# Expert weights split in four parts, one at the end of every tile, two experts ahead

## The chip, the cores and the metric

The kernel runs on one core of a Trainium2 chip. The metric is the device time in microseconds (us) of one execution; the figure for a kernel is the median of its runs. Five engines matter: TensorE (PE in the profile; PEld is its weight load), VectorE (DVE), ScalarE (ACT), GpSimd (POOL, which issues the indirect transfers here) and SyncE (SP, which issues the weight transfers). Each has its own instruction stream and they meet by semaphores.

## The reference

Two blocks over 2048 tokens of 512 features. The first picks one of four experts by the token's id, whose three matrices are all the same context matrix of 512 x 512. The second, which the change is about, is a mixture of 32 experts of which each token takes 8:

```python
x = x + tanh(g_xattn) * block1(layernorm(x), token_ids, ctx)
# block 2, on layernorm(x) as h (2048 x 512)
weights, idx = top_k(softmax(h @ wg.T), 8); weights /= sum(weights)
# for each expert e, over the rows that chose it
y = (silu(h @ w1[e]) * (h @ v1[e])) @ w2[e]      # w1, v1: 512 x 192; w2: 192 x 512
out[token] += weight * y
x = x + tanh(g_ffn) * out
```

## The kernel before, in words

The program has three stages. Stage one does block 1, the second layer norm and the router, 19 tiles of 128 rows. Stage two, the sort, gives each of the 2048 x 8 (token, expert) pairs a place, so that every expert owns whole tiles of 128 rows; it also writes small tables per tile, among them the tile's expert, and packs them four tiles to a 32-bit word (`tile_tables`, `tile_words`, on DVE, in the middle of the sort). Stage three runs over the 148 expert tiles; `m_rounds` runs twelve of them written out and the rest in a loop over groups of four. Each engine loads, at the start of a group, the words that it needs into registers (`value_load`, L317).

Float32 precision comes from splitting each operand into a 16-bit high part and a low part (the difference), and three matmuls for each product. So the weights of an expert (2560 columns of 128 partitions: w1 and v1 as 4 x 384, w2 as 2 x 512) are split too: SP loads them into one of two staging buffers, `wst` (L353 to L357); ScalarE copies them to `wsp` as the high part (L558), DVE subtracts for the low part (L1135). `wsp` has four slots. The split is cut in five parts of 512 columns; all five of expert e + 1 are done in the first tile of expert e. A branch in each tile (L587 on ScalarE, L1181 on DVE) chooses between a tile with them and one without.

A tile t in stage three, by engine, in the order of its stream:

- POOL: gather the rows of tile t + 4 (L454), add the result rows of tile t - 3 into the output (L467).
- PE: `up` of t (L657, 12 matmuls), transposes of the rows of t + 2 (L766), `down` of t - 2 (L797 to L802), transposes of the hidden rows of t - 1 (L787).
- ACT: silu of the gate half (`sil`, L573); high part of the hidden rows (`hhl`, L578); `y_out` of t - 2 (L565 and the small copy L566). With a split: part 0 after `sil`, parts 1 and 2 after L578, parts 3 and 4 after `y_out`.
- DVE: hidden = silu x gate weight x up (L1169, which waits for `sil`); `hT_out` of t + 2 (L1142, L1147, L1152); low part of the hidden rows (L1173, L1174, which wait for L578); `hidT_out` of t - 1 (L1158). With a split: the five low parts at the end, each waiting for its high part.

Semaphores count what is done: `s_whi` the high parts, `s_wlo` the low parts, `s_win` the landed transfers (16 for each of an expert's five). An engine's stream is in order: what stands behind a wait waits too.

Of the kernel before, what the change touches and what calls it, by code (L numbers as in the profile page):

```python
# [25 lines left out]
P = 128  # L26
# [11 lines left out]
ML = MT + 4  # L38
# [9 lines left out]
WPART = 5  # L48
# [34 lines left out]
def program(nc, x, itok, ctx4, g_x, g_f, wg, w1, v1, w2, out):  # L83
# [4 lines left out]
    with ExitStack() as ctx:  # L88
# [123 lines left out]
        t_next = sb("t_next", [1, ML], I32)  # L212
        t_words = sb("t_words", [1, 4, ML // 4], I32)
        t_word = sb("t_word", [1, 2, ML // 4], I32)
# [4 lines left out]
        wsp = sb("wsp", [P, SLOTS, 2, WEXP], BF16)  # L219
# [95 lines left out]
        def m_rounds(eng, step, words=None):  # L315
            def group(t):
                word = None if words is None else eng.value_load(words[0:1, dyn(t.n // 4 if t.i is None else t.i + t.c // 4, 1)],  # L317
                                                                 min_val=0, max_val=2 ** 30 - 1)
                for k in range(4):
                    step(t.plus(k), word, k)  # L320

            n = eng.value_load(m_groups[0:1, 0:1], min_val=0, max_val=(MT - M_PEEL) // 4)
            for t in range(0, M_PEEL, 4):
                group(At(None, t))
            with eng.Fori(0, n) as i:
                group(At(i, M_PEEL, 4))
            return At(n, M_PEEL, 4)

        def field(word, k):

            return (word >> (5 * k)) & 31
# [3 lines left out]
        def _(sp):  # L335
# [27 lines left out]
            with sp.Fori(1, E // 2) as i:  # L363
# [9 lines left out]
        def _(pool):  # L373
# [104 lines left out]
            end = m_rounds(pool, m_step, t_words[:, 3])  # L478
# [10 lines left out]
        def _(act):  # L489
# [64 lines left out]
            def split_high(e, n):  # L554

                act.wait_ge(s_win, e * 80 + 80)
                at = slice(n * WP, (n + 1) * WP)
                act.activation(wsp[:, dyn(e % SLOTS, 1), 0, at], wst[:, dyn(e % 2, 1), at], ACT.Copy).then_inc(s_whi, 1)  # L558
# [9 lines left out]
            def m_step(t, word, k):  # L568
                def part(t, split):

                    act.wait_ge(s_mu, t.plus(1).n)
                    at_least(act, s_a, t.n)
                    act.activation(sil[:, :], pu[t.mod(2)][:, 0:F], ACT.Silu).then_inc(s_sil, 1)  # L573
                    split(0)

                    act.wait_ge(s_a, t.plus(1).n)
                    at_least(act, s_hx, t.plus(-1).n)
                    act.activation(hhl[:, t.mod(2), 0:F], hid[:, t.mod(2)], ACT.Copy).then_inc(s_hh, 1)  # L578
                    split(1)
                    split(2)  # L580
                    if t.i is not None or t.n >= 2:
                        y_out(t.plus(-2))
                    split(3)
                    split(4)

                e = field(word, k)
                with act.If(e):  # L587
                    part(t, lambda n: split_high(e, n))
                with act.Else():
                    part(t, lambda n: None)  # L590

            for n in range(WPART):
                split_high(0, n)
# [13 lines left out]
            end = m_rounds(act, m_step, t_words[:, 2])  # L607
# [5 lines left out]
        def _(pe):  # L613
# [155 lines left out]
            def weights_of(e):  # L769
                slot = e % SLOTS  # L770
                return lambda rows, part, at, n: wsp[0:rows, dyn(slot, 1), part, at:at + n].rearrange("p a n -> p (a n)")

            def up(t, e):
# [3 lines left out]
                pe.wait_ge(s_wlo, e * WPART + WPART)  # L777
                at_least(pe, s_a, t.plus(-1).n)
                w = weights_of(e)
# [10 lines left out]
            def down(t, e):  # L790
# [3 lines left out]
                w = weights_of(e)  # L794
# [9 lines left out]
            def m_step(t, word, k):  # L804
                up(t, field(word, k))
                transpose_h(t.plus(2))
                if t.i is not None or t.n >= 2:
                    down(t.plus(-2), field(word, (4, 5, 0, 1)[k]))
# [8 lines left out]
            end = m_rounds(pe, m_step, t_words[:, 1])  # L817
            word = pe.value_load(t_words[0:1, 1, dyn(end.i + end.c // 4, 1)], min_val=0, max_val=2 ** 30 - 1)
            down(end.plus(-2), field(word, 4))
            transpose_hid(end.plus(-1))  # L820
            down(end.plus(-1), field(word, 5))
# [3 lines left out]
        def _(dve):  # L825
# [250 lines left out]
            def tile_tables():  # L1076
# [12 lines left out]
                alone(s, dve.tensor_scalar(t_flag[:, :], t_exp[0:1, :], E - 1.5, None, ALU.is_lt))  # L1089
                alone(s, dve.tensor_tensor(t_flag[:, :], t_flag[:, :], t_first[:, :], ALU.mult))  # L1090
                alone(s, dve.scalar_tensor_tensor(t_next[:, :], t_exp[0:1, :], 1.0, t_flag[:, :], ALU.add, ALU.mult))

            def tile_words():

                for n, src in ((0, t_expi), (2, t_next), (3, t_waits[:, 0:ML])):
                    tiles4 = src[:, :].rearrange("a (g c) -> a g c", c=4)
                    alone(s, dve.tensor_copy(t_words[:, n], tiles4[:, :, 0]))
                    for c in range(1, 4):
                        alone(s, dve.tensor_single_scalar(t_word[:, 0], tiles4[:, :, c], 5 * c, ALU.logical_shift_left))
                        alone(s, dve.tensor_tensor(t_words[:, n], t_words[:, n], t_word[:, 0], ALU.bitwise_or))  # L1100

                alone(s, dve.tensor_single_scalar(t_word[:, 0], t_words[:, 0], 10, ALU.logical_shift_right))
# [109 lines left out]
```

## Time and profile before

| | us |
|---|---|
| median of 3 runs (845.94 to 850.07) | 846.76 |
| the profiled execution, its time | 846.99 |
| the profiled execution, its span from first to last instruction | 845.2 |
| PE busy, of the span | 747.0 (88%) |
| DVE, ACT, POOL busy | 573.9, 441.5, 527.0 |

The profile is one execution. Busy times are unions of an engine's instructions; register operations, branches and semaphore waits of its sequencer are not counted in them. An idle stretch is put down to what ended it, and "issue" means that nothing the profile shows was waited for. Line numbers (L1169) are those of the printed kernel.

### The profile page before, as it was taken

What the parts mean: (1) busy time and instruction counts of PE and PEld (TensorE: products, weight loads), DVE (VectorE), ACT (ScalarE), POOL (GpSimd) and SP (SyncE); (2) the same over time, 40 slices, a digit from 0 to 9 for tenths busy, and PEclk for the clock granted to TensorE, in tenths of its full rate; (3) what the DMA queues carried; (4) which work ended last, traced back from release to release, by engine and by line L of the source; (5) the groups of instructions that cost most, each with busy time, mean ns of one, the idle gap of its engine ahead of it and who ended that gap; (6) DMA issues with size and microseconds to landing.
All of it is one profiled execution on the core that took longest, in us unless ns stands there. A gap on an engine that the chain in (4) does not pass through costs nothing.

```text
span 845.2 us, 25125 instructions
## 1 busy us (share of the span) xinstructions
PE 747.0 (88%) x5315; PEld 462.2 (55%) x5409; DVE 573.9 (68%) x2049; ACT 441.5 (52%) x1116; POOL 527.0 (62%) x454
## 2 busy tenths in 40 slices
PE   5699999955677889999999999999999999999991
PEld 4456556542234555556665666656666656656650
DVE  8568888879885656676667566766667566666650
ACT  3567777746952444544455444544455455444430
POOL 1568888860013476667666676677677766767762
PEclk9899999975557999999999999999999999999996
DMA  6613322220007779989999999989999999898873
GB/s 214 201 63 103 115 102 98 107 102 14 1 12 214 166 160 230 220 201 223 232 225 208 248 217 210 208 200 246 225 210 220 235 233 209 199 247 163 152 146 50
DMA packets 84708, 144.37 MB, mean 171 GB/s; under 512 B 8864, under 2 KB 41632, under 8 KB 84672
## 3 DMA queue, kind: packets, MB, share of 16 engines
q0 software_dynamic: 38272, 97.20, 53.3%
q1 hardware_dynamic: 46400, 46.76, 17.4%
q8 instruction: 14, 0.23, 0.1%
q14 instruction: 22, 0.18, 0.1%
HBM read 94.32 MB, written 49.61 MB: 170 GB/s over the span
## 4 chain that ended last, share of the span: by engine, by line
PE 50%; issue 6%; DMA 4%; ACT 2%; DVE 1%; DVEq 1%; ACTq 1%; POOL 1%; POOLq 0%
PE bank L657 27%; PE bank L766 6%; PE bank L798 4%; DMA out_rows<-cstage,s_i 3%; PE bank L802 3%; PE bank L799 3%; PE bank L801 3%; PE bank L787 2%; PE bank L797 2%; ACT wsp L558 2%; DMA xg<-table,g_i 1%; POOL out_rows L467 1%; DVEq L317 1%; DVE wsp L1135 0%; DVE guT L1158 0%
## 5 line engine op out<-in xcount | busy, mean ns | idle before, releaser
L467 POOL DMA_INDIRECT out_rows<-cstage,s_i x148 | 240.1, 1622 | 137.5 <-ACT s_i L566 54.5
L657 PE MATMUL bank<-wsp,xT 128*128 x1776 | 315.1, 328 | 6.3 <-issue 5.5
L657 PEld LDWEIGHTS bank<-wsp,xT 128*128 128x128 f16 x1776 | 168.4, 98 | 104.5 <-issue 9.7
L454 POOL DMA_INDIRECT xg<-table,g_i x152 | 152.2, 1002 | 116.3 <-DVE g_i L1128 59.4
L1169 DVE SCALAR_TENSOR_TENSOR th<-sil,gw,bank 128x192 f32<-128x192 f32 x148 | 61.2, 413 | 188.2 <-ACT sil L573 181.2
L573 ACT ACTIVATE sil<-bank 128x192 f32<-128x192 f32 x148 | 48.3, 326 | 164.0 <-PE bank L657 159.1
L578 ACT ACTIVATE guhl<-th 128x192 bf16<-128x192 f32 x148 | 53.6, 362 | 109.5 <-DVE th L1169 109.5
L1142 DVE COPY xT<-bank 128x1024 f16<-128x1024 f16 x150 | 102.5, 684 | 9.8 <-PE bank L766 9.8
L565 ACT ACTIVATE cstage<-bank 128x512 f32<-128x512 f32 x148 | 87.1, 589 | 33.5 <-PE bank L802 33.5
L766 PE MATMUL bank<-id_h,xg 128*128 128x128 f16 x1200 | 92.6, 221 | 13.4 <-DMA xg<-table,g_i 13.4
L1135 DVE TENSOR_TENSOR wsp<-wst,wsp (+1 forms) x160 | 99.1, 684 | 0.1
L766 PEld LDWEIGHTS bank<-id_h,xg 128*128 128x128 f16 x1200 | 80.1, 99 | 34.2 <-DMA xg<-table,g_i 8.9
L558 ACT ACTIVATE wsp<-wst (+1 forms) x160 | 92.5, 618 | 1.0
L798 PE MATMUL bank<-wsp,guT 128*128 x148 | 56.3, 381 | 6.2 <-DVE guT L1158 1.8
L657 PE MATMUL bank<-CT,xT 128*128 x220 | 52.9, 388 | 4.1 <-ACT xT L526 3.7
L787 PEld LDWEIGHTS bank<-id_b,guhl 128*128 128x128 bf16 x444 | 37.3, 98 | 35.0 <-DVE guhl L1174 0.3
L1158 DVE COPY guT<-bank 128x384 bf16<-128x384 bf16 x148 | 51.8, 350 | 6.8 <-PE bank L787 6.6
L799 PE MATMUL bank<-wsp,guT 128*128 x148 | 56.3, 381 | 0.0
L801 PE MATMUL bank<-wsp,guT 128*128 x148 | 56.3, 381 | 0.0
L802 PE MATMUL bank<-wsp,guT 128*128 x148 | 56.3, 381 | 0.0
L657 PE MATMUL bank<-CT,guT 128*128 x216 | 51.7, 379 | 2.3 <-ACT guT L518 1.7
L600 ACT ACTIVATE CT<-iota_h,m_lo 128x128 f16<-128x128 f16 x152 | 44.6, 385 | 10.7 <-DVE m_lo L1051 8.8
(228 smaller groups left out, 1051.7 us busy)
## 6 DMA issues: line engine op xcount, KB each, us to landing
wst<-in_L_ffn_w SPq DMA_DIRECT2D x32, 384.0 KB
wst<-in_L_ffn_v SPq DMA_DIRECT2D x32, 384.0 KB
wst<-in_L_ffn_w SPq DMA_DIRECT2D x32, 256.0 KB
wst<-in_L_ffn_w SPq DMA_DIRECT2D x64, 128.0 KB
cstage<-in_ctx SPq DMA_DIRECT2D x4, 1024.0 KB, 6.3
xg<-table,g_i POOLq DMA_INDIRECT x152
out_rows<-cstage,s_i POOLq DMA_INDIRECT x148
xg<-in_x,x_from POOLq DMA_INDIRECT x22, 3.8
```

The costliest lines, as they stand in the source:

```text
L454: pool.indirect_dma_start(hrow_w[:, r], None, table, bass.IndirectOffsetOnAxis(ap=g_i[:, r:r + 1], axis=0))\
L467: pool.indirect_dma_start(out, bass.IndirectOffsetOnAxis(ap=s_i[:, r:r + 1], axis=0), ysb[:, r], None, compute_op=ALU.add).then_inc(s_add[ ...
L558: act.activation(wsp[:, dyn(e % SLOTS, 1), 0, at], wst[:, dyn(e % 2, 1), at], ACT.Copy).then_inc(s_whi, 1)
L565: act.activation(ysb[:, t.mod(4)], py[t.mod(2)][:, :], ACT.Copy).then_inc(s_y, 1)
L657: mm_ = pe.matmul(dst, lhs[:, (part * KD + k) * P:(part * KD + k + 1) * P], weights(w, k), start=first and k == 0 and (part, w) == (0, 0), ...
L766: last = pe.transpose(tp[b][:, c * P:(c + 1) * P], hrow[:, t.mod(4), c * P:(c + 1) * P], id_h[:, :])
L798: pe.matmul(py[b][:, :], a, w2_(P, 1, 0), start=False, stop=False)
L799: pe.matmul(py[b][:, :], lo, w2_(P, 0, 0), start=False, stop=False)
L801: pe.matmul(py[b][:, :], c, w2_(P, 0, 1), start=False, stop=False)
L802: pe.matmul(py[b][:, :], c, w2_(P, 1, 1), start=False, stop=True).then_inc(s_md, 1)
L1135: dve.tensor_tensor(wsp[:, dyn(e % SLOTS, 1), 1, at], wst[:, dyn(e % 2, 1), at], wsp[:, dyn(e % SLOTS, 1), 0, at], ALU.subtract).then_inc( ...
L1142: dve.tensor_copy(hT[:, b], tp[b]).then_inc(s_hte, 1)
```

## The change

The split is cut in four parts of 640 columns instead of five of 512. The If/Else around the tile is gone on ScalarE and DVE. Instead each tile ends, on both engines, with one part of the weights of the expert after next; a tile beyond the expert's fourth repeats part 0 into a slot that is free. Which part goes from where to where comes from a packed word per tile, worked out on DVE in the sort. If an expert ends before its fourth tile, an `If` does all four parts in its last tile. Experts 0 and 1 are split ahead of the stage. SP's loads wait for a tile count instead of a count of experts.

```diff
-WPART = 5
+WPART = 4
...
-        wsp = sb("wsp", [P, SLOTS, 2, WEXP], BF16)
+        wsp = sb("wsp", [P, 2, SLOTS, WEXP], BF16)
+        wst_parts = wst[:, :, :].rearrange("p s (n w) -> p (s n) w", w=WP)
+        wsp_parts = wsp[:, :, :, :].rearrange("p h s (n w) -> p h (s n) w", w=WP)
...
+        def split_of(word, k):
+
+            return (word >> (7 * k + 4)) & 7, (word >> (7 * k)) & 15
...
+            for e in range(2, 4):
+                sp.wait_ge(s_win, 80 * e)
+                sp.wait_ge(s_wlo, WPART * (e - 1))
+                weights(e, e % 2)
+            sp.wait_ge(s_eready, 1)
+            with sp.Fori(2, E // 2) as i:
...
-                    sp.wait_ge(s_wlo, i * (2 * WPART) + WPART * (h - 1))
+                    tiles = sp.value_load(e_base[0:1, dyn(i * 2 + (h - 3), 1)], min_val=1, max_val=MT)
+                    sp.wait_ge(s_wlo, tiles + 2 * WPART)
...
+            def split_high(src, dst):
+
+                return act.activation(wsp_parts[:, 0, dyn(dst, 1)], wst_parts[:, dyn(src, 1)], ACT.Copy)
...
+            def m_step(t, words, k):
+                word, land = words
+                act.wait_ge(s_mu, t.plus(1).n)
+                at_least(act, s_a, t.n)
+                act.activation(sil[:, :], pu[t.mod(2)][:, 0:F], ACT.Silu).then_inc(s_sil, 1)
+
+                act.wait_ge(s_a, t.plus(1).n)
+                at_least(act, s_hx, t.plus(-1).n)
+                act.activation(hhl[:, t.mod(2), 0:F], hid[:, t.mod(2)], ACT.Copy).then_inc(s_hh, 1)
+                if t.i is not None or t.n >= 2:
+                    y_out(t.plus(-2))
+
+
+                act.wait_ge(s_win, ((land >> (7 * k)) & 31) * 80 + 240)
+                act.wait_ge(s_wlo, t.plus(2 * WPART).n)
+                src, dst = split_of(word, k)
+                with act.If((land >> (7 * k + 5)) & 1):
+                    for n in range(WPART):
+                        split_high((src & 4) + n, (dst & 12) + n)
+                split_high(src, dst).then_inc(s_whi, 1)
+
+            for e in range(2):
+                act.wait_ge(s_win, e * 80 + 80)
+                for n in range(WPART):
+                    split_high(e * WPART + n, e * WPART + n).then_inc(s_whi, 1)
...
-            end = m_rounds(act, m_step, t_words[:, 2])
+            end = m_rounds(act, m_step, [t_words[:, 1], t_words[:, 2]])
...
-                pe.wait_ge(s_wlo, e * WPART + WPART)
+                pe.wait_ge(s_wlo, WPART if t.i is None and t.n == 0 else t.plus(2 * WPART - 1).n)
...
+            def split_low(src, dst):
+                return dve.tensor_tensor(wsp_parts[:, 1, dyn(dst, 1)], wst_parts[:, dyn(src, 1)], wsp_parts[:, 0, dyn(dst, 1)],
+                                         ALU.subtract)
...
+                dve.wait_ge(s_whi, t.plus(2 * WPART + 1).n)
+                src, dst = split_of(word, k)
+                with dve.If((land >> (7 * k + 5)) & 1):
+                    for n in range(WPART):
+                        split_low((src & 4) + n, (dst & 12) + n)
+                split_low(src, dst).then_inc(s_wlo, 1)
+
+            for n in range(2 * WPART):
+                dve.wait_ge(s_whi, n + 1)
+                split_low(n, n).then_inc(s_wlo, 1)
```

In `tile_tables` three instructions go and some twenty come (slots, stages, the part's number, the two flags); `tile_words` packs four tables at once with 7 bits a tile instead of three one after the other with 5.

## Rows read from the trace of the kernel before

**Rows 1.** Windows by stage: length, busy of PE, PEld, DVE, ACT, POOL, granted clock, DMA, GB/s

```profile
0.00:197.00 197.00, 161.71 (x1068) 103.18 (x1089) 155.32 (x485) 119.90 (x216) 134.63 (x154) 0.92 0.36 120
...
313.00:822.00 509.00, 491.86 (x3719) 309.27 (x3785) 333.37 (x1220) 250.72 (x681) 354.28 (x271) 1.00 0.93 214
```

**Rows 2.** L1169: its instructions with first and last start; and the timeline at 313 us

```profile
L1169 DVE SCALAR_TENSOR_TENSOR th<-sil,gw,bank x148: 399/415/416, 263.6 to 822.1; 128x192 f32<-128x192 f32 x148
...
313.40 0.41 DVE L1169 SCALAR_TENSOR_TENSOR th<-sil,gw,bank 128x192 f32<-128x192 f32 x1 [0.99 <-ACT sil L573]
```

**Rows 3.** Timeline of PE (start, us): the transposes of three tiles

```profile
427.99 0.61 PE L766 MATMUL bank<-id_h,xg 128*128 128x128 f16 x8
...
431.63 0.61 PE L766 MATMUL bank<-id_h,xg 128*128 128x128 f16 x8
...
436.10 0.61 PE L766 MATMUL bank<-id_h,xg 128*128 128x128 f16 x8
```

**Rows 4.** Waits of PE, 312 to 822 us: total us, times, longest

```profile
PE bank L797 <- DVE guT L1158: 6.5, 8, 0.8
PE bank L657 <- issue: 5.5, 9, 0.6
```

**Rows 5.** Timeline of ACT and DVE around the ends of two split tiles

```profile
443.44 1.89 DVE L1135 TENSOR_TENSOR wsp<-wst,wsp  x3
445.25 0.40 DVE L1169 SCALAR_TENSOR_TENSOR th<-sil,gw,bank 128x192 f32<-128x192 f32 x1
...
511.49 1.89 DVE L1135 TENSOR_TENSOR wsp<-wst,wsp  x3
...
514.25 0.41 DVE L1169 SCALAR_TENSOR_TENSOR th<-sil,gw,bank 128x192 f32<-128x192 f32 x1 [0.87 <-issue]
...
514.77 0.36 ACT L578 ACTIVATE guhl<-th 128x192 bf16<-128x192 f32 x1 [2.51 <-DVE th L1169]
...
515.61 0.32 ACT L573 ACTIVATE sil<-bank 128x192 f32<-128x192 f32 x1
...
516.03 0.41 DVE L1169 SCALAR_TENSOR_TENSOR th<-sil,gw,bank 128x192 f32<-128x192 f32 x1
```

**Rows 6.** Register work of the sequencers by line: ns min/median/max

```profile
L558 ACTq FUSED_REGOPS  x186: 37/74/180, 263.3 to 783.4; - x186
...
L1135 DVEq FUSED_REGOPS  x310: 65/93/216, 264.6 to 785.7; - x155
...
L1181 DVEq COMPARE_BRANCH  x179: 43/56/74, 260.2 to 819.9; - x179
...
L317 DVEq TENSOR_LOAD <-t_words x37: 303/357/939, 259.5 to 809.3; - x37
L317 DVEq FUSED_REGOPS  x37: 190/197/197, 259.9 to 809.9; - x37
```

**Rows 7.** Groups of ACT's instructions: busy us, mean ns of one, idle before

```profile
L558 ACT ACTIVATE wsp<-wst (+1 forms) x160 | 92.5, 618 | 1.0
L565 ACT ACTIVATE cstage<-bank 128x512 f32<-128x512 f32 x148 | 87.1, 589 | 33.5 <-PE bank L802 33.5
L600 ACT ACTIVATE CT<-iota_h,m_lo 128x128 f16<-128x128 f16 x152 | 44.6, 385 | 10.7 <-DVE m_lo L1051 8.8 <-PE bank L747 1.8
```

**Rows 8.** Waits of SP's queue over the span: for the previous weight transfer

```profile
SPq L367 <- DMA wst<-in_L_ffn_w: 86.0, 15, 9.4
```

**Rows 9.** Timeline of DVE in the sort: first and last of the tables' instructions

```profile
224.85 0.23 DVE L1089 TENSOR_SCALAR t_flag<-t_exp 1x164 f32<-1x164 f32 x1
...
231.16 0.14 DVE L1107 TENSOR_SCALAR m_groups<-m_tot 1x1 int32<-1x1 f32 x1
```

**Rows 10.** Timeline of DVE and PE at the start of the expert tiles

```profile
249.70 3.10 DVE L1135 TENSOR_TENSOR wsp<-wst,wsp 128x512 bf16<-128x512 f32 x5
...
254.38 1.01 PE L766 MATMUL bank<-id_h,xg 128*128 128x128 f16 x8 [5.91 <-DMA xg<-table,g_i]
...
255.50 0.69 DVE L1142 COPY xT<-bank 128x1024 f16<-128x1024 f16 x1 [2.71 <-PE bank L766]
```

More of the change, by code:

```diff
@@ L310, in slot_groups, with m_rounds @@
                     step(At(i, c, SORT_RING))
[L315 removed]
+        def m_rounds(eng, step, words):
             def group(t):
[L317 to L318 removed]
+                at = t.n // 4 if t.i is None else t.i + t.c // 4
+                word = [eng.value_load(w[0:1, dyn(at, 1)], min_val=0, max_val=2 ** 30 - 1) for w in words]
+                word = word if len(word) > 1 else word[0]
                 for k in range(4):
@@ L566, in y_out @@
                 act.activation(s_i[:, t.mod(4):t.mod(4) + 1], m_row[:, dyn(t.n, 1)], ACT.Copy).then_inc(s_si, 1)
[L568 to L593, printed above, removed]
+            def m_step(t, words, k):
[19 more added lines that the diff above has]
+                    split_high(e * WPART + n, e * WPART + n).then_inc(s_whi, 1)
             def steps(sl):
@@ L1158, in hidT_out @@
                 dve.tensor_copy(hidT[:, b], th_[b][:, 0:3 * P]).then_inc(s_hxe, 1)
-            def m_step(t, word, k):
-                def part(t, split):
-                    b = t.mod(2)
-                    n = t.plus(1).n
-                    dve.wait_ge(s_gw, n)
-                    dve.wait_ge(s_sil, n)
-                    dve.wait_ge(s_mu, n)
-                    dve.scalar_tensor_tensor(hid[:, b], sil[:, :], gw[:, b:b + 1], pu[b][:, F:GU], ALU.mult, ALU.mult).then_inc(s_a, 1)
-                    hT_out(t.plus(2))
-                    dve.wait_ge(s_hh, n)
-                    dve.tensor_tensor(hhl[:, b, F:F + F2], hid[:, b, P:F], hhl[:, b, P:F], ALU.subtract)
-                    dve.tensor_tensor(hhl[:, b, F + F2:3 * P], hid[:, b, 0:P], hhl[:, b, 0:P], ALU.subtract).then_inc(s_hl, 1)
-                    if t.i is not None or t.n >= 1:
-                        hidT_out(t.plus(-1))
-                    for c in range(WPART):
-                        split(c)
-                e = field(word, k)
-                with dve.If(e):
-                    part(t, lambda c: split_low(e, c))
-                with dve.Else():
-                    part(t, lambda c: None)
@@ L1186, in _, with m_step @@
-            for n in range(WPART):
-                split_low(0, n)
+            def m_step(t, words, k):
+                word, land = words
+                b = t.mod(2)
+                n = t.plus(1).n
+                dve.wait_ge(s_gw, n)
+                dve.wait_ge(s_sil, n)
+                dve.wait_ge(s_mu, n)
+                dve.scalar_tensor_tensor(hid[:, b], sil[:, :], gw[:, b:b + 1], pu[b][:, F:GU], ALU.mult, ALU.mult).then_inc(s_a, 1)
+                hT_out(t.plus(2))
+                dve.wait_ge(s_hh, n)
+                dve.tensor_tensor(hhl[:, b, F:F + F2], hid[:, b, P:F], hhl[:, b, P:F], ALU.subtract)
+                dve.tensor_tensor(hhl[:, b, F + F2:3 * P], hid[:, b, 0:P], hhl[:, b, 0:P], ALU.subtract).then_inc(s_hl, 1)
+                if t.i is not None or t.n >= 1:
+                    hidT_out(t.plus(-1))
+                dve.wait_ge(s_whi, t.plus(2 * WPART + 1).n)
[4 more added lines that the diff above has]
+                split_low(src, dst).then_inc(s_wlo, 1)
@@ L1190, in _ @@
             hT_out(At(None, 1))
[L1191 removed]
+            end = m_rounds(dve, m_step, [t_words[:, 1], t_words[:, 2]])
             hidT_out(end.plus(-1))
```

91 lines of the change are left out of this document (50 added, 41 removed).

## The prediction

> **What bounds the kernel now.** I read the span by stages first [rows 1]. The stage of the expert tiles, 313 to 822 us, has TensorE busy 491.9 of 509 us at the full granted clock (1.00, the 2.4 GHz level). Then the starts inside that stage. DVE's first instruction of a tile (L1169) starts at 313.40 for tile 12 and at 822.1 for tile 147, the last: 508.7 us for 135 tiles, 3.768 us each [rows 2]. On TensorE two tiles follow each other in 3.64 us (the transposes at 427.99 and 431.63), which is its bare work, since nothing is idle in between; the next start, 436.10, comes 4.47 us later [rows 3]. So the change can win 135 x (3.768 - 3.64) = 17 us there, no more. The list of waits agrees: of TensorE's idle time in that stage 6.5 us are for DVE's L1158 and 5.5 us for its own sequencer ("issue") [rows 4].
>
> Those waits come from the tiles that carry the five parts of a split. In such a tile the last three parts on DVE end at 511.49 + 1.89 = 513.38 and L1169 of the next tile starts only at 514.25, 0.87 us idle "by issue", because a group of four tiles ends there; at 445.25 the next tile follows parts that end at 443.44 + 1.89 = 445.33 with no idle at all [rows 5]. The split is thus nearly hidden now: five parts make DVE late once in 4 or 5 tiles, and the tiles between give the time back.
>
> **The new order makes a loop.** Today the tiles between two splits have no link from ScalarE's end to DVE's end. After the change every tile has one: ScalarE's part is the last thing it does in tile t, behind L578 and y_out; DVE's part waits for that same part (the count t + 9) and is the last thing DVE does in tile t; L1169 of tile t + 1 is queued behind it on DVE, and L578 of tile t + 1 needs L1169. Nobody can run ahead: L1169, L578, y_out, high part, low part, next L1169. Its length is a lower bound for the tile. I add it up.
>
> - To L578: 514.77 - 514.25 = 0.52 [rows 5].
> - L578 to ScalarE's part. The engine needs 0.84: L578 at 514.77, then y_out's two instructions, and the one behind them at 515.61 [rows 5]. Meanwhile its sequencer must work out the wait for the transfer, the wait t + 8, the condition and two addresses. Register instructions of this kind took 0.037 to 0.180 (ScalarE's L558, median 0.074) and 0.065 to 0.216 (DVE's L1135, median 0.093) [rows 6]. Some ten of them, with the pause after each, which no row shows, I estimate at 1.2. Bounds: 0.84, all hidden, to 1.4.
> - The high part: 640 columns instead of 512. 512 took 0.618 [rows 7]; by y_out's 0.589 for 512 and L578's 0.36 for 192 [rows 5, 7] a column costs 0.72 ns, so 0.71. Bounds 0.62, no dearer, to 0.77, in proportion.
> - DVE sees it: at most the 0.11 between L1169's end (514.25 + 0.41) and L578's start [rows 5]; I take 0.05.
> - DVE's sequencer stands in the wait, so only now come two register operations, a branch and three addresses: 3 x 0.056 + 0.216 + 2 x 0.093 = 0.57 [rows 6], with pauses I estimate 0.9. Bounds 0.57 to 1.3.
> - The low part until the next instruction may start: three took 1.89, 0.63 each [rows 5]; for 640 columns 0.63, no dearer, to 0.79, in proportion; taken 0.73, as a part of the 0.63 is a fixed cost.
>
> 0.52 + 1.2 + 0.71 + 0.05 + 0.9 + 0.73 = 4.11. Every fourth tile also has the end of a group: 0.87 today with one word loaded, and the second word adds 0.357 + 0.197 = 0.55 [rows 5, 6], so 1.42, or 0.36 per tile (bounds: the 0.87 alone, 0.22; twice the load's median, 0.5). The tile takes **4.47 us**, bounds 0.52 + 0.84 + 0.62 + 0 + 0.57 + 0.63 + 0.22 = 3.40 and 0.52 + 1.4 + 0.77 + 0.11 + 1.3 + 0.79 + 0.5 = 5.39. Above 3.64 the loop sets the time and TensorE waits: 135 x (4.47 - 3.768) = **+94.8 us**.
>
> A rule to weigh here: the Trainium skill, "Runtime: NRT & Kernel Launch" (Instruction fetch mechanics), says that a taken branch to a place outside the fetched window stalls the engine, and that this makes run-time control flow dear. By it the removed If/Else would give a stall back in each tile; the row at 445.25, which follows across that very branch without idle, says that there is nothing to give back, so my sum has 0 for it.
>
> **The other edits.**
> - If/Else removed: 0, as the same row at 445.25 shows [rows 5]; what hides it is a part still running, and with one part instead of five what is left of it (one If) is in the 0.9 above.
> - 160 parts become 8 + 148 with 25% more columns. Alone hidden: DVE's tile is 1.78 (514.25 to 516.03) [rows 5] plus 0.73, below 3.64. If an expert had under four tiles, four more parts would run in one tile, some 3 us; 148 tiles over 32 experts are 4.6 each, so I count none.
> - Sort stage, DVE. It ends the stage, so its time counts. The removed stretch runs from 224.85 to the last two instructions (231.16): 3 + 21 + 4 instructions in 6.3 us [rows 9]. New: some 20 over 164 columns at about 0.3 (L1089 took 0.23, and most of the new ones do more) or 5.9, and seven over all four tables at once, 164 columns like L1089 again, some 2.4 with the last two; 8.3 in all, **+2.0** (0 to 4).
> - First parts, 8 instead of 5: DVE 249.70 + 8 x 0.73 = 255.5, and it waits for TensorE until 255.50 anyway: 0 [rows 10]. ScalarE's three more, 2.1 us, lie in its 8.8 us wait before the sort: 0 [rows 7]. Without that cover each costs its 0.7.
> - Weight transfers. A load now starts when expert e - 4 is through and is wanted in the first tile of e - 2, one expert and one tile or about 5 tiles, 18 us, later. SP, once it has issued one, waited at most 9.4 us for its landing [rows 8]: 0. ScalarE's new wait on it stands before its part, with sil of the next tile behind it.
> - TensorE's `up` now waits for the low part of two tiles ago, with all its matmuls behind: done by then in either case, 0. POOL's words are only repacked, and its add comes no later: 0.
> - Tiles 0 to 11 take 313.40 - 263.60 = 49.8 us now, held up by gathers; 12 x 4.47 = 53.6, so **+4** (0 to 10).
>
> Sum on the profiled execution, 846.99 (span 845.2 and 1.8 around it): 846.99 + 94.8 + 2.0 + 4 = 947.8. The median shown is 0.2 lower: **947.6 us**.
>
> **Rivals.**
> - *The loop fits under TensorE's step.* If the register work runs ahead on both engines, the tile is 3.64, TensorE sets it and all lateness goes: 847 - 17 + 2 = 832. It decides at a loop of 3.64, so it needs nearly every term at its lower bound. "Advanced Engine Details and Errata" of the Trainium skill (Engine Queue Depths) gives ScalarE and VectorE 8 places, by which the sequencers would run that far ahead, and the time would be this 832. Against it, in this trace: the 0.87 us idle by issue behind five queued parts, and that a wait in front of a register operation holds the sequencer itself. 0.09.
> - *A draw.* Loop 3.72 to 3.79: 843 to 851. Speaks for it only that both ends lie about it. 0.03.
> - *TensorE's clock falls.* It would idle in every tile. At the low level eight transposes took 1.01 us instead of 0.61 [rows 3, 10], a tile about 6; over half the stage some 1,050. Against: the first stage has TensorE busy 82% at 0.92 [rows 1], and 3.64 of 4.47 is 81% too. 0.05.
> - *Loads land late.* They would have to take some 18 us from their issue, where SP now waits at most 9.4 [rows 8]; each us beyond comes 28 times, so 1.2 us give 980. 0.02.
> - The forecast, the loop at 3.85 or more: 0.81.
>
> **Numbers.** 0.5% (4.2 us) is about what a measurement of this kernel can tell from no change. Faster 0.09, within 0.03, slower 0.88. For the range I cut the loop at 3.85 and 4.85 (the ends of all terms together are unlikely): 847 + 11 + 4 = 862 and 847 + 146 + 10 = 1,003.
>
> **What would show it.** Right: L1169 to L1169 about 4.5 us in every tile, longer every fourth; DVE idle before the low part (L1135) with ScalarE's part as the releaser; TensorE's longest waits on DVE or on L1142's copy, and busy about 80% of the stage. Wrong: tiles at 3.64 with TensorE never idle (register work hidden), ScalarE idle on the transfer, or a granted clock below 0.95 after 313 us.

## The result, and the profile after

The changed kernel took 952.36 us (median of 4 runs, 948.57 to 953.31) beside 847.6 us for the kernel before on the same chip: 1.1227 times as long, with a 95% interval of 1.1198 to 1.1256. The forecast was 947.6 us.

The profiled execution has a span of 949.9 us against 845.2. The stages first: windows of the kernel after, columns as in [rows 1].

```profile
256.00:316.00 60.00, 48.19 (x335) 28.70 (x339) 32.71 (x115) 23.02 (x56) 28.26 (x23) 0.93 0.75 187
316.00:925.00 609.00, 521.44 (x3714) 316.50 (x3781) 352.22 (x1215) 266.46 (x674) 347.84 (x270) 0.99 0.82 177
```

The tiles do as much on TensorE as before (3,714 matmuls recorded against 3,719, and one of `up` takes a median of 0.326 us in both traces) but are spread over 609 us where it was 509 [rows 1]: busy 86% instead of 97%. The granted clock is 0.99, since the lower level was granted in three stretches of 3.4 us. TensorE waits. The starts of the tiles (L1200 is the former L1169), first the group of instructions, then the timeline at tile 12:

```profile
L1200 DVE SCALAR_TENSOR_TENSOR th<-sil,gw,bank x148: 405/408/416, 262.9 to 927.6; 128x192 f32<-128x192 f32 x148
...
318.75 0.41 DVE L1200 SCALAR_TENSOR_TENSOR th<-sil,gw,bank 128x192 f32<-128x192 f32 x1 [0.97 <-issue]
```

From 318.75 to 927.6 are 608.8 us for 135 tiles: **4.510 us each** instead of 3.768 [rows 2], which is 100.2 us. The rest: the first tile starts 0.7 earlier (262.9), tiles 0 to 11 take 55.9 instead of 49.8 (+6.1), and the tail after the last start 0.8 less. Together 104.8, the 104.7 by which the spans differ.

One round of the loop is seen in the timeline of DVE and ACT (start, us, idle before and its releaser). L1167 is the low part, L574 the high part, L592 the former L578, L581 and L582 are y_out.

```profile
519.95 0.41 DVE L1200 SCALAR_TENSOR_TENSOR th<-sil,gw,bank 128x192 f32<-128x192 f32 x1
...
523.20 0.83 DVE L1167 TENSOR_TENSOR wsp<-wst,wsp  x1 [1.42 <-ACT wsp L574]
523.95 0.41 DVE L1200 SCALAR_TENSOR_TENSOR th<-sil,gw,bank 128x192 f32<-128x192 f32 x1
...
520.38 0.36 ACT L592 ACTIVATE guhl<-th 128x192 bf16<-128x192 f32 x1 [1.81 <-DVE th L1200]
520.65 0.58 ACT L581 ACTIVATE cstage<-bank 128x512 f32<-128x512 f32 x1
521.13 0.19 ACT L582 ACTIVATE s_i<-m_row 128x1 int32 x1
521.56 0.74 ACT L574 ACTIVATE wsp<-wst  x1 [0.23 <-issue]
```

Read it in order of time: 519.95, 520.38, 521.56, end 522.30, 523.20, 523.95. But for 0.23 us by issue ahead of the high part, each engine is idle only for the other: L592 had stood 1.81 us for L1200, and the low part 1.42 us for the high part. 4.00 us go round with no one else in it. The list of waits of the stage says the same for all tiles (330 to 925 us: total, times, longest):

```profile
ACT guhl L592 <- DVE th L1200: 252.2, 132, 3.1
DVE wsp L1167 <- ACT wsp L574: 190.4, 132, 2.2
...
DVE th L1200 <- issue: 60.0, 33, 2.1
...
PE bank L811 <- DVE guT L1190: 37.0, 33, 1.4
...
PE bank L672 <- DVE wsp L1167: 25.4, 33, 0.8
```

Both links of the loop occur 132 times, in every tile of the stretch. The last three rows occur 33 times, once per group of four: that is where the lateness reaches TensorE in one piece, since DVE starts the next group late "by issue", and `down` and `up` get their operands late. Such a group end in DVE's timeline:

```profile
531.30 0.83 DVE L1167 TENSOR_TENSOR wsp<-wst,wsp  x1 [1.40 <-ACT wsp L574]
533.77 0.41 DVE L1200 SCALAR_TENSOR_TENSOR th<-sil,gw,bank 128x192 f32<-128x192 f32 x1 [1.65 <-issue]
```

2.47 us from the low part to the next tile where a plain tile has 0.75. The register work behind it, by line (ns min/median/max, first and last start; L1212 and L1167 are the test and the addresses of the low part, L325 the loading of the words):

```profile
L1212 DVEq COMPARE_BRANCH  x148: 56/56/67, 265.2 to 930.1; - x148
...
L1167 DVEq FUSED_REGOPS  x296: 64/105/118, 265.6 to 930.7; - x148
...
L325 DVEq FUSED_REGOPS  x99: 65/190/190, 335.2 to 915.1; - x99
...
L325 DVEq TENSOR_LOAD <-t_words x66: 301/316/1153, 334.9 to 914.0; - x66
```

The 66 loads are 33 pairs. Taken apart, the first of a pair has a median of 0.307 us and the second 0.976.

Of the four tiles of a group, the median times from start to start, worked out from the starts of L1200 (or of the line that took its place) in each trace; the fourth holds the group end:

| kernel | 1st | 2nd | 3rd | 4th | mean tile |
|---|---|---|---|---|---|
| before | 3.64 | 4.01 | 3.64 | 4.42 | 3.768 |
| after | 3.97 | 4.00 | 4.10 | 6.00 | 4.510 |
| e1_high_first | 2.81 | 3.66 | 3.74 | 4.99 | 3.799 |
| e2_wait_behind_if | 3.62 | 3.66 | 3.75 | 5.07 | 4.020 |
| e3_one_word_no_if | 3.63 | 3.66 | 3.75 | 4.12 | 3.794 |
| e4_low_twice | 4.66 | 4.73 | 4.79 | 6.02 | 5.052 |
| e5_high_first_low_twice | 3.62 | 4.40 | 4.34 | 5.07 | 4.360 |
| e6_high_first_lean | 3.52 | 3.64 | 3.64 | 3.90 | 3.675 |
| e7_high_first_wait_behind | 2.82 | 3.66 | 3.74 | 4.98 | 3.795 |
| e8_two_words_no_if | 3.62 | 3.66 | 3.74 | 5.20 | 4.055 |
| e9_low_twice_counted_first | 3.57 | 3.73 | 3.65 | 4.31 | 3.824 |
| e10_flag_per_group | 2.50 | 5.96 | 3.64 | 12.06 | 6.164 |
| e11_flag_in_word | 3.53 | 3.64 | 3.64 | 3.88 | 3.676 |
| e12_short_block | 3.43 | 3.64 | 3.64 | 3.98 | 3.677 |

### The profile page after: what moved, and what is told of

It reads as the page before. It is cut to its first block and busy times, and to the rows that moved or that the text cites. A ratio compares the mean times of both kernels' runs of the same rounds, so it can differ in the third digit from the quotient of the medians.

```text
span 949.9 us, 26734 instructions
## 1 busy us (share of the span) xinstructions
PE 777.9 (82%) x5315; PEld 469.0 (49%) x5409; DVE 598.6 (63%) x2046; ACT 461.4 (49%) x1112; POOL 520.9 (55%) x454
## 5 line engine op out<-in xcount | busy, mean ns | idle before, releaser
L485 POOL DMA_INDIRECT out_rows<-cstage,s_i x148 | 234.3, 1583 | 250.3 <-ACT s_i L582 194.1
L672 PE MATMUL bank<-wsp,xT 128*128 x1776 | 321.2, 332 | 50.2 <-DVE wsp L1167 26.0
L1167 DVE TENSOR_TENSOR wsp<-wst,wsp (+1 forms) x156 | 128.1, 825 | 214.9 <-ACT wsp L574 209.1
L592 ACT ACTIVATE guhl<-th 128x192 bf16<-128x192 f32 x148 | 53.7, 363 | 277.0 <-DVE th L1200 275.7
L574 ACT ACTIVATE wsp<-wst (+1 forms) x156 | 114.1, 736 | 37.1 <-issue 35.8
L1174 DVE COPY xT<-bank 128x1024 f16<-128x1024 f16 x150 | 102.6, 684 | 4.4 <-PE bank L781 4.4
L1200 DVE SCALAR_TENSOR_TENSOR th<-sil,gw,bank 128x192 f32<-128x192 f32 x148 | 60.6, 409 | 67.1 <-issue 62.1
L581 ACT ACTIVATE cstage<-bank 128x512 f32<-128x512 f32 x148 | 85.7, 579 | 10.9 <-PE bank L816 10.9
L811 PE MATMUL bank<-wsp,guT 128*128 x75 | 29.0, 386 | 40.0 <-DVE guT L1190 40.0
L812 PE MATMUL bank<-wsp,guT 128*128 x148 | 56.4, 381 | 3.8
L816 PE MATMUL bank<-wsp,guT 128*128 x148 | 56.9, 385 | 0.0
L815 PE MATMUL bank<-wsp,guT 128*128 x148 | 56.8, 384 | 0.0
L813 PE MATMUL bank<-wsp,guT 128*128 x148 | 56.4, 381 | 0.0
```

The source lines that it names most:

```text
L485: pool.indirect_dma_start(out, bass.IndirectOffsetOnAxis(ap=s_i[:, r:r + 1], axis=0), ysb[:, r], None, compute_op=ALU.add).then_inc(s_add[ ...
L574: return act.activation(wsp_parts[:, 0, dyn(dst, 1)], wst_parts[:, dyn(src, 1)], ACT.Copy)
L581: act.activation(ysb[:, t.mod(4)], py[t.mod(2)][:, :], ACT.Copy).then_inc(s_y, 1)
L672: mm_ = pe.matmul(dst, lhs[:, (part * KD + k) * P:(part * KD + k + 1) * P], weights(w, k), start=first and k == 0 and (part, w) == (0, 0), ...
L812: pe.matmul(py[b][:, :], a, w2_(P, 1, 0), start=False, stop=False)
L815: pe.matmul(py[b][:, :], c, w2_(P, 0, 1), start=False, stop=False)
```

## The experiments

The theory is the loop of the prediction: L1200, L592, y_out, high part, low part, next L1200, longer than TensorE's step of 3.64 us. The rival is work: DVE and ACT now have 25% wider parts, eight of them ahead of the stage and one in every tile, and that costs what it costs wherever it stands. Each edit is against the changed kernel, and each ratio is to the kernel before with its 95% interval. The kernel before ran beside every group of them, at 846.5 to 847.1 us, so their times compare with each other.

**e1_high_first: cut the loop at ScalarE.** The same instructions, in another order within the tile.

```diff
                 act.activation(sil[:, :], pu[t.mod(2)][:, 0:F], ACT.Silu).then_inc(s_sil, 1)
+                act.wait_ge(s_win, ((land >> (7 * k)) & 31) * 80 + 240)
+                act.wait_ge(s_wlo, t.plus(2 * WPART).n)
...
+                split_high(src, dst).then_inc(s_whi, 1)
                 act.wait_ge(s_a, t.plus(1).n)
...
                     y_out(t.plus(-2))
-                act.wait_ge(s_win, ((land >> (7 * k)) & 31) * 80 + 240)
-                act.wait_ge(s_wlo, t.plus(2 * WPART).n)
...
-                split_high(src, dst).then_inc(s_whi, 1)
```

> ScalarE's part moves from behind y_out to between sil and L578 (hhl); work and counts stay. Loop theory: the low part then waits for something that does not hang on L1200 of its own tile, the loop is cut, DVE's own tile (about 3.15 us, 2 us more at the end of a group) just fits under TensorE's 3.64: 833 to 860 us. Rival, the work itself (148 parts of 640 columns, two words a group, an If in each tile) is too much for the two engines in any order: 935 to 955.

Measured: 857.97 us, 1.0125 [1.0108, 1.0142]. Of the 104.8 us that the change had cost, 94 are gone, with no work taken away. The work rival falls. 3.799 us a tile is still above 3.64; e6, e7 and e11 ask why.

**e2_wait_behind_if: keep the loop, shorten it on DVE.** The wait stood in front of the register work of DVE's part; now the test of the If comes ahead of the wait.

```diff
-                dve.wait_ge(s_whi, t.plus(2 * WPART + 1).n)
                 src, dst = split_of(word, k)
                 with dve.If((land >> (7 * k + 5)) & 1):
+                    dve.wait_ge(s_whi, t.plus(2 * WPART + 1).n)
                     for n in range(WPART):
                         split_low((src & 4) + n, (dst & 12) + n)
+                dve.wait_ge(s_whi, t.plus(2 * WPART + 1).n)
                 split_low(src, dst).then_inc(s_wlo, 1)
```

> DVE's wait for the high part moves behind the If's test (and into its body). Loop theory: the two register operations and the branch, 0.34 us of the 0.87 behind the wait, are then done while DVE stands idle anyway: 0.34 x 147 = 50 less, 895 to 910 us. Rival (work): the same instructions are all still there, 945 to 955.

Measured: 885.93 us, 1.0455 [1.0438, 1.0473], a little faster than the loop theory's 895 to 910. From the end of the high part to the low part the median fell from 0.85 to 0.91 us to 0.50 to 0.56, which is the test that no longer stands behind the wait. The same instructions run; 66 us depend on which side of a wait they are on. The group end fell too, which was not expected (2.75 to 2.18 us from the low part to the next tile): the second word's load took 0.40 here instead of 0.98.

**e3_one_word_no_if: take the register work away on DVE.** It leaves out the case of an expert with under four tiles, which these inputs don't have.

```diff
-            def m_step(t, words, k):
-                word, land = words
+            def m_step(t, word, k):
...
-                with dve.If((land >> (7 * k + 5)) & 1):
-                    for n in range(WPART):
-                        split_low((src & 4) + n, (dst & 12) + n)
                 split_low(src, dst).then_inc(s_wlo, 1)
...
-            end = m_rounds(dve, m_step, [t_words[:, 1], t_words[:, 2]])
+            end = m_rounds(dve, m_step, [t_words[:, 1]])
```

> DVE loses the If and with it the second word of a group; an expert of fewer than four tiles would no longer be split in full (there is none here). Loop theory: 0.34 us less in each tile and 0.6 to 0.9 less at each of 37 ends of a group: 70 to 80 less, 868 to 888 us. Rival (work): what goes is register work that no engine counts as busy, 945 to 955.

Measured: 853.83 us, 1.0075 [1.0059, 1.0092], below the range that the loop theory gave. The group end gave back 1.52 us (2.75 to 1.23) where 0.6 to 0.9 had been reckoned. The plain tiles come down to 3.63 to 3.75 and the fourth to 4.12.

**e4_low_twice: lengthen the loop.** DVE does each low part a second time, into scratch, ahead of the one that counts.

```diff
+                at_least(dve, s_twice, t.n)
                 dve.wait_ge(s_whi, t.plus(2 * WPART + 1).n)
...
+                dve.tensor_tensor(scrap[:, :], wst_parts[:, dyn(src, 1)].rearrange("p a w -> p (a w)"),
+                                  wsp_parts[:, 0, dyn(dst, 1)].rearrange("p a w -> p (a w)"), ALU.subtract).then_inc(s_twice, 1)
                 split_low(src, dst).then_inc(s_wlo, 1)
```

> After the change's order, DVE does each low part a second time, into a scratch buffer. Loop theory: it lies in the loop, 0.74 us and 0.1 to 0.4 of addresses in each tile, 0.85 to 1.1 x 147: 1,075 to 1,115 us. Rival (work): DVE is idle for 215 us in front of its parts and takes it from there, 952 to 975.

Measured: 1028.81 us, 1.2166 [1.213, 1.2203]: far past the rival's 952 to 975, but under the loop theory's 1,075 to 1,115. Plain tiles grew by 0.69 to 0.73 us, as said for the loop; the fourth hardly grew (6.00 to 6.02). There the low part to the next tile fell from a median of 2.75 to 2.08 us: the loop end and the first of its two loads run while the extra subtraction does. That was missing from what the theory was made to say.

**e5_high_first_low_twice: the same extra work where the loop was cut.** The edits of e1 and of e4 together.

> ScalarE's part ahead of hhl, and each low part on DVE done twice, the second time into scratch. Loop theory: the same extra instruction that cost 75 us inside the loop now lies outside it. DVE's own work of a plain tile becomes 1.78 + 0.73 + 0.73 = 3.24 us, below TensorE's 3.64, so only the group ends can lengthen, by 0.1 to 0.7 us each, 34 times: 861 to 883 us. Rival (DVE's added work counts wherever it stands): 858 + 75 = about 925 to 940.

Measured: 933.44 us, 1.1024 [1.0986, 1.1062]. The theory's number fails and the rival's is hit. The timeline of ACT shows what was overlooked (L576 is here the high part, L602 hhl and L1169 the low part):

```profile
524.80 0.74 ACT L576 ACTIVATE wsp<-wst  x1 [2.24 <-DVE wsp L1169]
525.45 0.35 ACT L602 ACTIVATE guhl<-th 128x192 bf16<-128x192 f32 x1
```

ScalarE's part has a wait of its own, for the low part of the tile before (count t + 8, `s_wlo`), and it stood 2.24 us in it; hhl is right behind the part and DVE's hidden low parts wait for hhl. The list of waits puts 49 of these down to a landing, but in all 135 tiles of the loop the part starts 0.69 to 0.73 us after the counted low part of the tile before has ended, so it is the low part that releases it. So e1's order cuts one loop and closes a second: low part, high part of the next tile, hhl, DVE's hidden low parts and copy, register work, low part. The doubled instruction stood in front of the counted one, inside that second loop. e1 itself has that loop at 3.66 to 3.74, just above TensorE's step.

**e9_low_twice_counted_first: the same, with the counted part first.** Against e5, on DVE; the second subtraction has the same size, and takes old data, so that it needs nothing of the slots, and no run-time addresses either.

```diff
-                dve.tensor_tensor(scrap[:, :], wst_parts[:, dyn(src, 1)].rearrange("p a w -> p (a w)"),
-                                  wsp_parts[:, 0, dyn(dst, 1)].rearrange("p a w -> p (a w)"), ALU.subtract).then_inc(s_twice, 1)
                 split_low(src, dst).then_inc(s_wlo, 1)
+                dve.tensor_tensor(scrap[:, :], old_f[:, :], old_h[:, :], ALU.subtract).then_inc(s_twice, 1)
```

> As the run with ScalarE's part ahead of hhl and each low part doubled (933 us), but the counted low part comes first and the second subtraction, of old data into scratch, behind it. New theory for the 933: with the high part early there is a second loop, since ScalarE's part waits for the low part of the tile before (count t + 8) and hhl stands behind it: low part, high part, hhl, hidden low parts, register work, low part. The doubled work stood inside that loop; now the count is up before it. So plain tiles fall back from 4.34 to 4.40 to about 3.65 to 3.8 us: 856 to 878 us. Rival (DVE's added 0.74 us counts wherever it stands): 925 to 940 as before.

Measured: 861.62 us, 1.0171 [1.0143, 1.0199]. Its DVE timeline has both subtractions in every tile (L1171 counted, L1221 extra), at the same duration, with 3.72 and 3.65 us from one counted part to the next:

```profile
523.12 0.83 DVE L1171 TENSOR_TENSOR wsp<-wst,wsp  x1 [0.24 <-issue]
523.86 0.82 DVE L1221 TENSOR_TENSOR zero_row<-xn 128x640 bf16<-128x640 f32 x1
...
526.84 0.82 DVE L1171 TENSOR_TENSOR wsp<-wst,wsp  x1 [0.41 <-issue]
527.58 0.82 DVE L1221 TENSOR_TENSOR zero_row<-xn 128x640 bf16<-128x640 f32 x1
...
530.49 0.82 DVE L1171 TENSOR_TENSOR wsp<-wst,wsp  x1 [0.33 <-issue]
```

The order of the two instructions decides 72 us; the extra one's addresses, which also went, can be little of it, as the plain tiles of e5 were longer than those of e1 by 0.60 to 0.74 us, no more than the instruction itself. That is the clearest evidence against the work rival: 0.74 us more of DVE in each tile, in and out of a loop, 75 us and 4 us beside e1.

**e7_high_first_wait_behind** (e1 and e2 together).

> ScalarE's part ahead of hhl, and DVE's wait for it put behind the test of the If; all of the computation is kept. Loop theory: the second word's load at the group end shortens as it did with the wait moved alone (group end 2.75 to 2.18 us), and TensorE was waiting 0.64 us per group of four at the group ends, so most of the 0.57 comes back: 838 to 850 us. Rival (with the high part early the wait is met already, so its place means nothing): 855 to 861, as with the high part moved alone.

Measured: 857.38 us, 1.0115 [1.0087, 1.0143]. No gain over e1; the rival holds. With the high part early, the wait is met when DVE comes to it, and nothing stands behind it.

**e8_two_words_no_if** tells the second word from the branch at the group end. It leaves out what e3 leaves out, but keeps both words.

```diff
-                with dve.If((land >> (7 * k + 5)) & 1):
-                    for n in range(WPART):
-                        split_low((src & 4) + n, (dst & 12) + n)
                 split_low(src, dst).then_inc(s_wlo, 1)
```

> DVE loads both words at the group end but has no If (it leaves out the case of an expert with fewer than four tiles). It tells the second word from the branch. If the second word's load is what lengthens the group end: 1.23 us with one word becomes 1.8 to 2.4, 34 times, so 854 + 20 to 41 = 874 to 895 us. If the branch is it: the group end stays near 1.2 and the time at 853 to 860. Plain tiles should stay at 3.64 to 3.75 in both cases, since the If is gone from the loop.

Measured: 887.93 us, 1.0486 [1.0449, 1.0522]. Plain tiles as in e3, the fourth 5.20 instead of 4.12; 2.18 us from the low part to the next tile instead of 1.23. One more word in a register costs 0.95 us per group, 34 us in all. The other 0.57 of the changed kernel's 2.75 goes with the place of the If's test and not with the If: e2 keeps the If and has 2.18 too.

**e6_high_first_lean**: e1's order and e3's lean DVE, so both causes at once. It leaves out what e3 leaves out.

> ScalarE's part ahead of hhl, and DVE without the If and without the second word (it leaves out the case of an expert with fewer than four tiles). Loop theory: the loop through ScalarE's part is gone and DVE's group end falls from about 2.7 to about 1.2 us, so TensorE's step of 3.64 us sets nearly every tile: 833 to 846 us, faster than the kernel before. Rival (something shared by both kernels so far, at about 3.79 us a tile, is the floor, for example ScalarE's own two words at the group end): 851 to 857, as with either edit alone.

Measured: 840.19 us, 0.9911 [0.9885, 0.9936], faster than the kernel before. TensorE is busy 491.38 of 495 us, and the tile is 3.675, so hardly anything is left:

```profile
320.00:815.00 495.00, 491.38 (x3707) 308.03 (x3773) 372.88 (x1213) 255.04 (x675) 351.11 (x268) 1.00 0.94 216
```

**e10_flag_per_group**: e6 made whole again. A spare bit of the first word says whether any tile of the group ends an expert early.

```diff
...
+            def m_group(t, at):
+                word, land = (t_words[0:1, n, dyn(at, 1)] for n in (1, 2))
+                word = dve.value_load(word, min_val=0, max_val=2 ** 30 - 1)
+                with dve.If((word >> 28) & 1):
+                    land = dve.value_load(land, min_val=0, max_val=2 ** 30 - 1)
+                    for k in range(4):
+                        m_step(t.plus(k), word, k, land)
+                with dve.Else():
+                    for k in range(4):
+                        m_step(t.plus(k), word, k)
```

> ScalarE's part ahead of hhl; on DVE one word per group, whose spare bit 28 says whether any tile of the group ends an expert early; only then the second word is loaded and the four tiles run with the If, otherwise without. All of the computation is kept. Four more instructions in the sort, about 1 us. Loop theory: as the lean kernel at 840.2, plus 1 us in the sort, plus one compare and branch at each group end, 0 to 0.4 us of which part is made up: 840 to 850 us, the middle 844. Rival (a branch around a whole group is dear, a taken branch of this length costing about what the second word does): 857 or more.

Measured: 1178.63 us, 1.391 [1.3875, 1.3946], the worst of all: the theory's 840 to 850 fails, and the rival had named a branch as dear as a second word, not one of several us. The waits of the stage, 400 to 1,100 us, have a new row (L1206 is here the first instruction of a tile):

```profile
DVE th L1206 <- issue: 260.2, 28, 12.3
```

The timeline of DVE shows one of these places (L1174 is the low part):

```profile
611.41 0.83 DVE L1174 TENSOR_TENSOR wsp<-wst,wsp  x1 [0.39 <-issue]
620.65 0.41 DVE L1206 SCALAR_TENSOR_TENSOR th<-sil,gw,bank 128x192 f32<-128x192 f32 x1 [8.42 <-issue]
```

And the rows of DVE's sequencer by line, 610 to 622 us, show what it did there (L335 is the loop's end and head, L1233 the flag's test; the last figures are first and last start):

```profile
L335 DVEq COMPARE_BRANCH  x1: 73/73/73, 611.5 to 611.5; - x1
L335 DVEq FUSED_REGOPS  x1: 74/74/74, 616.5 to 616.5; - x1
...
L1233 DVEq COMPARE_BRANCH  x1: 56/56/56, 617.4 to 617.4; - x1
```

5.0 us pass between the branch back (611.5) and the next instruction (616.5), and from the flag's branch at 617.4 to the next tile at 620.65 another 3. Over all rounds the medians from the start of a branch to DVE's next register instruction are 4.2 us for the branch back and 3.7 us for the flag's. The changed kernel needs 0.4 us or less at the same place, as the first and last starts of its loop end show, 330 to 920 us:

```profile
L333 DVEq COMPARE_BRANCH  x33: 62/63/63, 334.4 to 912.9; - x33
L333 DVEq FUSED_REGOPS  x33: 74/74/74, 334.8 to 913.2; - x33
```

In e10 the queue that brings instructions is at work throughout the stage; the queues of e10, then those of the changed kernel, 330 to 800 us (packets, MB, share of 16 engines):

```profile
q14 instruction: 96, 0.79, 0.6%
q8 instruction: 1, 0.02, 0.0%
```

```profile
q0 software_dynamic: 23247, 56.06, 61.8%
q1 hardware_dynamic: 31737, 30.50, 21.8%
q8 instruction: 1, 0.02, 0.0%
```

That is about five packets a round. TensorE's clock adds to the loss. Its window of e10's stage, columns as in [rows 1]:

```profile
330.00:1130.00 800.00, 553.51 (x3595) 321.58 (x3594) 351.30 (x1156) 246.80 (x643) 353.81 (x257) 0.84 0.59 132
```

The granted clock is 0.84 where the changed kernel had 0.99. TensorE stood idle 6.75 us for DVE at the group end above, until 622.86, and in every round the lower level (1.2 GHz) was granted for 6.8 to 10.2 us around the end of that pause; the `up` behind the one before took 3.40 us (from 601.24) and one at the full clock 2.11 (from 613.55). The second tile of a group, 5.96 us in the table instead of 3.64, holds this.

**e12_short_block** is e10 with one tile instead of four in the flagged block. It leaves out the rest of such a group; the block never runs here.

```diff
-                    for k in range(4):
+                    for k in range(1):
                         m_step(t.plus(k), word, k, land)
```

> As the run with the flag around a whole group (1,179 us), but the flagged block, which never runs with these inputs, holds one tile instead of four (it leaves out three tiles of a group that has an expert under four tiles; there is none here). DVE's loop body falls from 275 to 149 instructions, with the same branches taken. If the length of the code that is jumped over and back is the cause (instructions that have to be fetched again): 840 to 850 us, and no packets on the instruction queue in the stage. If the branch at the group end itself is the cause: 1,150 to 1,190 us as before.

Measured: 841.15 us, 0.9922 [0.9892, 0.9953]. 126 instructions that are never executed cost e10 337 us, the stalls and the fall of the clock behind them together (no run parts the two); without them the same branches are nearly free:

```profile
L335 DVEq COMPARE_BRANCH  x34: 56/63/69, 333.7 to 819.2; - x34
L335 DVEq FUSED_REGOPS  x33: 74/74/74, 334.0 to 804.8; - x33
```

0.3 us from branch to head at the first (333.7 to 334.0), and one packet on the instruction queue q14 from 330 to 800 us instead of 96.

**e11_flag_in_word**: all of the computation, with short code. Under the flag's bit each tile loads the second word and runs the four parts as a loop.

```diff
...
+                src, dst = split_of(word, k)
+                with dve.If((word >> 28) & 1):
+                    dve.wait_ge(s_whi, t.plus(2 * WPART + 1).n)
+                    at = t.n // 4 if t.i is None else t.i + t.c // 4
+                    land = dve.value_load(t_words[0:1, 2, dyn(at, 1)], min_val=0, max_val=2 ** 30 - 1)
+                    with dve.If((land >> (7 * k + 5)) & 1):
+                        with dve.Fori(0, WPART) as n:
+                            split_low((src & 4) + n, (dst & 12) + n)
                 dve.wait_ge(s_whi, t.plus(2 * WPART + 1).n)
-                src, dst = split_of(word, k)
-                with dve.If((land >> (7 * k + 5)) & 1):
-                    for n in range(WPART):
-                        split_low((src & 4) + n, (dst & 12) + n)
                 split_low(src, dst).then_inc(s_wlo, 1)
...
```

> ScalarE's part ahead of hhl, DVE's wait behind the If, one word per group on DVE; its spare bit 28 (any tile of the group ends an expert early) is tested in each tile, and only under it the second word is loaded and the four parts run, as a loop of four. All of the computation is kept, and the body of DVE's loop stays about as long as in the changed kernel (188 instructions against 182; the run with the flag around the whole group has 275). Loop theory: as the lean kernel at 840.2, plus about 1 us in the sort, plus a test per tile that plain tiles took 3.66 to 3.74 us with: 840 to 850 us, the middle 844. Rival (any test of the flag makes DVE late, as the one around a group did): 857 or more.

Measured: 842.52 us (12 runs), 0.9948 [0.9927, 0.9969]: faster than both kernels with nothing left out (the part under the flag stands in the program and doesn't run with these inputs). e7 has the same order and a test in each tile as well, but loads two words per group: 857.38 us. So the second word at the group end is most of what kept e1 and e7 above TensorE's step. 3.676 us a tile, TensorE busy from end to end:

```profile
320.00:815.00 495.00, 494.73 (x3769) 307.81 (x3767) 374.13 (x1214) 255.65 (x674) 382.95 (x270) 1.00 0.94 215
```

## Why the prediction held, and which of its terms did not

- **What bounds the kernel, and what a change can win.** TensorE's step of 3.64 us [rows 3] is the floor: e6, e11 and e12 end at 3.675 to 3.677 a tile, and win 4 to 7 us of the 17 that the prediction gave as the most. From tile 12 to the last start they win 12 us; 6 to 8 of these are given back elsewhere, most of it in the sort and in tiles 0 to 11.
- **The loop** is shown: by the two waits in every tile, and by runs that cut it (e1), shorten it (e2, e3) and lengthen it (e4). Its plain terms, medians over the stage: L1200 to L592 0.44 to 0.53 (predicted 0.52); to the high part 1.12 to 1.28 (1.2); the high part 0.74 (0.71); from its end to the low part 0.85 to 0.91 (0.05 + 0.9); to the next L1200 0.74 (0.73). Sums of 3.97 to 4.10 against 4.11.
- **The group end is the term that was mis-sized.** The prediction added 1.42 us, of which 0.55 for the second word, by a load of 0.357. The low part to the next tile took a median of 2.75 there, 2.01 more than in a plain tile, so 0.50 per tile and not 0.36. One word alone gives 1.23 in all (e3, without the If), so the second word, with the test behind the wait, costs 1.52 in this kernel, and 0.95 in e8. Its load took 0.98 and not 0.357. The row of loads did have 0.939 as its longest [rows 6], and the bound of twice the median (0.5) was right by chance. Plain tiles a little short and the group end 0.6 long nearly cancel: 4.47 against 4.51, and +94.8 against +100.2 us.
- **Sort stage**: +2.0 was too much. The new instructions run from 224.10 to 231.93, 7.8 us; the old ones from 224.85 [rows 9] to the end of the one behind the last row there, at 231.48, 6.6 us. So +1.2, and DVE's first parts start 0.45 later than before. The timeline of DVE, the old tables' last instruction, then the new ones' first and last and the first parts:

```profile
231.34 0.14 DVE L1108 TENSOR_SCALAR m_groups<-m_groups 1x1 int32<-1x1 int32 x1
...
224.10 0.06 DVE L1104 MEMSET gu<- 1x2 int32 x1
...
231.79 0.14 DVE L1142 TENSOR_SCALAR m_groups<-m_groups 1x1 int32<-1x1 int32 x1
...
250.15 5.97 DVE L1167 TENSOR_TENSOR wsp<-wst,wsp 128x640 bf16<-128x640 f32 x8
256.29 0.69 DVE L1174 COPY xT<-bank 128x1024 f16<-128x1024 f16 x1 [0.16 <-PE bank L781]
```

  The eight first parts took 0.74 each and ended at 256.1; hT follows at 256.29, 0.8 later than before [rows 10], yet the first tile is not late (262.9 against 263.6). That is luck of the one execution as far as the traces tell: e1 to e9 have the same sort, and their first tiles start at 263.8 to 267.6.
- **Tiles 0 to 11**: +6.1 where +4 was said. All the runs have 51.4 to 57.6 us there, e6 and e11, without the loop, 53.0 and 54.8. So the loop is not all of it. TensorE's waits for gathered rows in that stretch rose too, from 4.4 us before to 7.0 in the changed kernel, 8.1 in e6 and 8.8 in e11; why the gathers come later stays open.
- **The transfers** are hidden, as said: ScalarE has no wait for one in the stage, and SP's longest wait for a landing is 8.9 us in the waits of its queue, near the 9.4 of before [rows 8].

```profile
SPq L384 <- DMA wst<-in_L_ffn_w: 180.1, 28, 8.9
```

- **Rivals.** *The loop fits under TensorE's step* (832) did not happen. The sequencers do run ahead where nothing stops them: in e9 the low part follows with 0.24 to 0.41 us idle although its test and addresses come before it. Behind a wait they don't, 0.85 to 0.91 us as measured, and e2 moved a third of a microsecond of it out of the loop by moving the wait. By the 8 places of the Trainium skill ("Advanced Engine Details and Errata", Engine Queue Depths), read as the prediction read them there, the time would be 832; the runs agree with it where no wait stops the sequencer, and not behind one. *The clock falls*: granted 0.99, no; in e10, where TensorE stood idle in one long piece at each group end, it did fall (0.84). TensorE's busy share was 86% and not the 80% that was named as a sign.
- **The removed branch at 0** held. In the kernel before, DVE's sequencer goes on a median of 0.20 us after the start of L1181's branch, 0.26 at most, and the changed kernel's loop end needs 0.4 us. A stall behind a taken branch does exist here, as e10 shows: medians of 4.2 and 3.7 us, with 96 packets of instructions. The Trainium skill, "Runtime: NRT & Kernel Launch" (Instruction fetch mechanics), says that a taken branch to a place outside the fetched window waits until that place has been fetched; e10's trace agrees, and e12's, with one such packet and 0.3 us, is in keeping with it. It was no term of this change, whose loop shows no such stall.

## What to carry to other kernels

When two engines hand something to each other in every iteration, write down the ring of hand-overs through both instruction streams and add it up before looking at busy shares: here 0.74 us of extra work on DVE cost 75 us inside such a ring and 4 us outside it. What stands behind a wait in the stream is in the ring, register work and tests included, so do those ahead of the wait, let the counted instruction come first, and put a part that others wait for ahead of what can wait. Watch the length of a loop's body too: code that never runs cost e10 337 us, three times what the loop of hand-overs cost the changed kernel.

## What the runs showed of the hardware that was not expected

- The price of loading a second word into a register isn't fixed: 0.31 us for the first on DVE, and for the second, the same load from the same table, a median of 0.98 (after), 0.47 (e8), 0.40 (e2) or 0.30 (e1). On ScalarE the second took 0.28 in the changed kernel and 0.81 in e1. What makes it long the runs don't show.
- A loop body of 275 instructions on DVE (e10, counted in the compiled program) was fetched again in each round, about five packets and some 8 us; bodies of 149 (e12), 182 (after), 188 (e11) and 249 (before) were not. Where between them, and whether the place of the code counts beside its length, wasn't tried.
